# Splitting X into two fp32r parts and computing y from six fp32r products, with V0, V1, q and the reciprocals reordered

**Profile.** The page is one execution under the profiler, slowest core; times in us unless marked ns, Lnnn a source line. Parts: engine busy times, 40 slices in busy tenths (PEclk is TensorE's granted clock), DMA queues, the critical chain, the costliest instruction groups (busy, mean ns, idle before and its releaser), DMA issues.

```text
span 474.9 us, 18171 instructions
## 1 busy us (share of the span) xinstructions
PE 426.3 (90%) x7712; PEld 314.5 (66%) x7712; DVE 321.6 (68%) x578; ACT 278.3 (59%) x644; POOL 270.9 (57%) x260
## 2 busy tenths in 40 slices
PE   4798899899998999999998999999999899999992
PEld 1676667667676776767676677767667676776750
DVE  6555676667677676676766677576766767776765
ACT  8565655556656565665655565664656566565440
POOL 3344656464656656566663765667366465747570
PEclk9999999899999999999999999999999999999995
DMA  5643434445454455545445354444635444453322
GB/s 208 230 163 104 165 136 164 150 141 189 156 178 159 140 197 162 194 149 172 154 149 199 126 212 160 157 160 136 230 123 207 139 165 162 154 179 118 120 73 88
DMA packets 29383, 75.60 MB, mean 159 GB/s; under 512 B 4408, under 2 KB 8632, under 8 KB 29304
## 3 DMA queue, kind: packets, MB, share of 16 engines
q1 hardware_dynamic: 29304, 74.46, 45.2%
HBM read 51.70 MB, written 10.42 MB: 131 GB/s over the span
## 4 chain that ended last, share of the span: by engine, by line
PE 65%; DMA 12%; issue 10%; DVE 7%; ACT 2%; POOL 2%; SPq 1%; POOLq 0%; DVEq 0%
DMA rbs<-kept 12%; PE sc L923 11%; PE pv L945 6%; PE misc L819 5%; PE misc L854 5%; PE dn L956 5%; PE misc L829 5%; PE sc L931 5%; PE misc L820 4%; PE misc L821 4%; DVE Vz L686 4%; PE mx L913 2%; PE mx L909 2%; POOL mex L400 2%; PE misc L838 2%
## 5 line engine op out<-in xcount | busy, mean ns | idle before, releaser
L400 POOL TENSOR_TENSOR mex<-nmx,i2b 128x512 bf16<-128x512 bf16 x128 | 138.6, 1104 | 108.0 <-DVE nmx L701 108.0
L537 ACT ACTIVATE PT<-sc,nb 128x256 f32<-128x256 f32 x256 | 109.1, 475 | 106.7 <-PE sc L931 106.3
L701 DVE TENSOR_REDUCE nmx<-mx 128x8 bf16<-128x512 f32 x128 | 82.3, 685 | 22.6 <-PE mx L913 21.4
L923 PE MATMUL sc<-Qz,ks 64*64 64x128 f32 x2048 | 71.5, 278 | 1.5 <-DVE nmx L701 1.5
L923 PEld LDWEIGHTS sc<-Qz,ks 64*64 64x64 f32 x2048 | 55.9, 134 | 14.2 <-issue 14.2
L413 POOL TENSOR_TENSOR Odl<-On,Odh 128x512 fp32r<-128x512 f32 x30 | 38.3, 1275 | 34.4 <-DVE Odh L730 34.4
L956 PE MATMUL dn<-PT,third 128*32 128x128 f32 x1024 | 40.2, 274 | 7.7 <-issue 7.7
L945 PEld LDWEIGHTS pv<-PT,Vz 128*32 128x32 f32 x2048 | 31.6, 109 | 22.5 <-ACT PT L537 12.1
L281 POOL TENSOR_TENSOR Gl<-G,Gh 128x512 fp32r<-128x512 f32 x30 | 37.8, 1282 | 9.8 <-DVE Gh L737 9.8
L945 PE MATMUL pv<-PT,Vz 128*32 128x64 f32 x2048 | 42.2, 222 | 0.5 <-ACT PT L537 0.5
L408 POOL TENSOR_TENSOR R<-R,Y 128x512 f32<-128x512 f32 x30 | 38.3, 1278 | 5.6 <-DVE R L612 5.6
(11 more groups left out here) (110 smaller groups left out, 804.0 us busy)
## 6 DMA issues: line engine op xcount, KB each, us to landing
G<-g_in SPq DMA_DIRECT2D x16, 512.0 KB, 3.8
XT<-xT_in SPq DMA_DIRECT2D x16, 512.0 KB, 3.6
GT<-gT_in SPq DMA_DIRECT2D x16, 512.0 KB, 4.7
Qz<-qs SPq DMA_DIRECT2D x64, 128.0 KB, 2.6
X<-x_in SPq DMA_DIRECT2D x16, 512.0 KB, 3.5
maskb<-mask_in SPq DMA_DIRECT2D x16, 512.0 KB, 4.3
rbs<-kept SPq DMA_DIRECT2D x31, 256.0 KB
y_out<-R SPq DMA_DIRECT2D x15, 512.0 KB, 3.3
```

Of the source, the lines that this page charges most:

```text
L400: nc.gpsimd.tensor_tensor(mex[:, n % 2, r], nmx[:, n % 2, r, :, None].to_broadcast([C, 2 * HR, CH]), i2b[:, None, :].to_broadcast([C, 2 * ...
L537: nc.scalar.activation(PT[:, n % 2, c].rearrange("p (r a) q -> p r (a q)", r=RG), SC[:, :, C * c:C * c + C], ACT.Exp, bias=nb[:, col:col + ...
L701: nc.vector.tensor_reduce(nmx[:, n % 2, r, :], MX[r][:].rearrange("p (h k) -> p h k", k=CH), AX_X, ALU.max, negate=True).then_inc(mx_taken, 1)
L923: pe.matmul(SC[o, r, C * c:C * c + C], ks[k, par, tokens(s, c)], slots(Qz[par][k, :, tokens(s, c)], e), start=(c == 0), stop=False, skip_g ...
```

**Timings so far.**

| | us |
|---|---|
| three runs | 483.67, 480.75, 476.28 |
| profiled execution, its own time | 476.75 |
| its span (granted TensorE clock 0.986) | 474.9 |
| TensorE busy | 426.3 (90%) |
| VectorE busy | 321.6 (68%) |
| ScalarE busy | 278.3 (59%) |
| GpSimd busy | 270.9 (57%) |
| GpSimd `Odl` difference, 128x512, x30 | 38.3, 1275 ns each |
| ScalarE `Y` copy, 128x512, in the timeline | 0.59 each |
| an fp32r product of 512 columns, in the chain that ended last | 0.23 to 0.24 each |
| share of TensorE in the chain that ended last | 65% |
| share of the DMA `rbs<-kept` in it | 12% |

**Computes.**

```python
# layer 0, by batch; channels first
def xca(q, k, v):                        # 8 heads of 16 channels
    attn = softmax(einsum('bhni,bhnj->bhij', q, k) * scale)
    return einsum('bhnd,bhde->bhne', v, attn)
res_p2r = xca(heads(rgb, wq_rgb), heads(geo, wk_point), heads(geo, wv_point)) @ proj_p2r.T
res_r2p = xca(heads(geo, wq_point), heads(rgb, wk_rgb), heads(rgb, wv_rgb)) @ proj_r2p.T
y = (rgb + res_p2r).T + (geo + res_r2p).T
# layer 1: chunks of 64 tokens, 8 heads, q = k = v = ctx_4096
scores = einsum('bnqhd,bnkhd->bnhqk', qh, kh) * scale + where(mask > 0, 0, NEG)
out = einsum('bnhqk,bnkhd->bnqhd', softmax(scores), vh)
out = (out @ W_out.T + b_out).T * mask + y
return (out - mean(out)) * rsqrt(var(out) + 1e-5)    # over the 1024 tokens
```

**Modification.** X gets a high and a low fp32r part. ScalarE rounds it (`round_x`, two copies of 128x512) after the narrowing of k, and GpSimd makes the difference (`split_x`, two of 128x512) behind the spread of the maxima of the third group; X of the next batch is loaded once the split is done, no longer once y1 is made. VectorE splits both 128x128 matrices of y together, and each half of y is six fp32r products, where it was three and one fp32 product (two instructions). V0 is made ahead of M and evicted ahead of M's copy and ahead of `mask_rows`; V1 is evicted ahead of `normalise(before, 1)`; `narrow_q(at, 0)` follows its eviction; and the reciprocals are read back ahead of the load of XT and GT.

```diff
@@ -29,7 +29,7 @@
 ACT = mybir.ActivationFunctionType
 AX_X = mybir.AxisListType.X
 
-PLACE = {0: ["bo", "M", "V0", "k0", "k1"], 1: ["A", "V1", "q0", "S"], 2: ["QA", "wo0", "q1", "wo1", "PM"], 3: ["y0", "y1"]}
+PLACE = {0: ["bo", "V0", "M", "k0", "k1"], 1: ["A", "V1", "q0", "S"], 2: ["QA", "wo0", "q1", "wo1", "PM"], 3: ["y0", "y1"]}
 ORDER = [name for s in range(NQ) for name in PLACE[s]]
 FRONT = ["q0", "q1", "k0", "k1", "V0", "V1"]
 BACK = ["wo0", "wo1"]
@@ -103,8 +103,9 @@
         rs0 = sb("rs0", [C, 2])
         ET = sb("ET", [C, 2, C])
         QAsb = Asb
-        WYG, WYX = sb("WYG", [C, C]), sb("WYX", [C, C])
-        WYh, WYl = sb("WYh", [C, C], F32R), sb("WYl", [C, C], F32R)
+        WY = sb("WY", [C, 2, C])
+        WYh, WYl = sb("WYh", [C, 2, C], F32R), sb("WYl", [C, 2, C], F32R)
+        Xh, Xl = sb("Xh", [C, T], F32R), sb("Xl", [C, T], F32R)
 
         Y = sb("Y", [C, 2, T])
         qs = sb("qs", [C, T])
@@ -150,6 +151,7 @@
         maskb_in = sem("maskb_in")
         x_in, g_in, turned_in, rows_in = sem("x_in"), sem("g_in"), sem("turned_in"), sem("rows_in")
         g_high, g_split = sem("g_high"), sem("g_split")
+        x_high, x_split = sem("x_high"), sem("x_split")
         wy_high, wy_split = sem("wy_high"), sem("wy_split")
         misc_ready = [sem("misc_ready0"), sem("misc_ready1")]
         misc_out = [sem("misc_out0"), sem("misc_out1")]
@@ -334,11 +336,10 @@
                 back = at.b() >= 0 and at.b() > 0
                 if back:
                     keep_recips(before(at), 1)
+                    load_recips(before(at), 1)
                 if at.b() >= 0 and has_front(at):
                     wait_use(sp, misc_ready, at, "M", 1)
                     load_turned(at.b(1))
-                if back:
-                    load_recips(before(at), 1)
                 if more:
                     past(sp, mbias_ready, at, 1, 1, 1)
                     load_rows(at.b(2))
@@ -376,7 +377,7 @@
                     evicted(sp, at, "wo1")
                     load_mask(at.b())
                 if at.b() >= 0 and has_front(at):
-                    wait_use(sp, misc_ready, at, "y1", 1)
+                    past(sp, x_split, at, 2, 0, 2)
                     load_x(at.b(1))
             batches(body)
             sp.wait_ge(stored, 16 * B)
@@ -406,6 +407,12 @@
                 evicted(pool, at, f"wo{j}")
                 r = R[:, HALF * j:HALF * j + HALF]
                 nc.gpsimd.tensor_tensor(r, r, Y[:, nxt(at), HALF * j:HALF * j + HALF], ALU.add).then_inc(added, 1)
+
+            def split_x(at, j):
+
+                past(pool, x_high, at, 2, 0, j + 1)
+                cols = slice(HALF * j, HALF * j + HALF)
+                nc.gpsimd.tensor_tensor(Xl[:, cols], X[:, cols], as32(Xh[:, cols]), ALU.subtract).then_inc(x_split, 1)
 
             def split_od(at, j):
 
@@ -437,6 +444,8 @@
                 if not at.b() < 2:
                     root(before(at))
                 spread_max(at, 2)
+                split_x(at, 0)
+                split_x(at, 1)
                 if back:
                     split_od(before(at), 1)
                 spread_max(at, 3)
@@ -499,6 +508,13 @@
                 for e in range(2):
                     ins = nc.scalar.copy(v_home(nxt(at), j, 0, e), v_made(src, 0, e))
                 ins.then_inc(out_sem(at, f"V{j}"), 1)
+
+            def round_x(at, j):
+                past(act, x_in, at, 16, 0, 16)
+                if j == 0 and at.b() > 0:
+                    wait_use(act, misc_ready, before(at), "y1", 1)
+                cols = slice(HALF * j, HALF * j + HALF)
+                nc.scalar.copy(Xh[:, cols], X[:, cols]).then_inc(x_high, 1)
 
             def layer0(at, name):
                 src = take(act, at, name) if name != "S" else None
@@ -557,13 +573,16 @@
                 if back:
                     raw(before(at), 1)
                 exps(at, 0, 0, 1, 2, 3)
+                if more:
+                    evict_v(at, 0)
                 layer0(at, "M")
                 if more:
-                    evict_v(at, 0)
                     evict_k(at, 0)
                     evict_k(at, 1)
                     narrow_k(at, 0)
                     narrow_k(at, 1)
+                round_x(at, 0)
+                round_x(at, 1)
                 exps(at, 1, 0)
                 layer0(at, "A")
                 exps(at, 1, 1)
@@ -572,6 +591,7 @@
                 exps(at, 1, 2, 3)
                 if more:
                     evict_q(at, 0)
+                    narrow_q(at, 0)
                 layer0(at, "S")
                 raw(at, 0)
                 exps(at, 2, 0)
@@ -581,7 +601,6 @@
                     evict_q(at, 1)
                 exps(at, 2, 2, 3)
                 if more:
-                    narrow_q(at, 0)
                     narrow_q(at, 1)
                 exps(at, 3, 0, 1, 2)
                 layer0(at, "y0")
@@ -669,13 +688,12 @@
                     nc.vector.transpose(ET[:].rearrange("p a c -> p (a c)"), E0[:].rearrange("p a c -> p (a c)")).then_inc(l0_turned, 1)
                 if name == "PM":
                     src = take(dve, at, name)
-                    for w, dst in enumerate((WYG, WYX)):
-                        ins = nc.vector.tensor_tensor(dst[:], src[:, C * w:C * w + C], ident, ALU.add)
-                    ins.then_inc(out_sem(at, name), 1)
+                    nc.vector.tensor_tensor(WY[:], src[:, 0:2 * C].rearrange("p (w c) -> p w c", w=2),
+                                            ident[:, None, :].to_broadcast([C, 2, C]), ALU.add).then_inc(out_sem(at, name), 1)
                     evicted(dve, at, name)
-                    nc.vector.tensor_copy(WYh[:], WYG[:]).then_inc(wy_high, 1)
+                    nc.vector.tensor_copy(WYh[:], WY[:]).then_inc(wy_high, 1)
                     past(dve, wy_high, at, 1, 0, 1)
-                    nc.vector.tensor_tensor(WYl[:], WYG[:], as32(WYh[:]), ALU.subtract).then_inc(wy_split, 1)
+                    nc.vector.tensor_tensor(WYl[:], WY[:], as32(WYh[:]), ALU.subtract).then_inc(wy_split, 1)
             def front(at, name):
                 n, a = nxt(at), at
                 if name in ("V0", "V1"):
@@ -773,18 +791,17 @@
                     src = take(dve, at, "bo")
                     nc.vector.tensor_tensor(bo[:], src[:, 0:1], bcol[:, 2:3], ALU.add).then_inc(out_sem(at, "bo"), 1)
                 if more:
+                    front(at, "V0")
                     mask_rows(at)
-                if more:
-                    front(at, "V0")
                 if back and at.b(-2) >= 0:
                     norm(before(at))
                 if back and at.b(-2) >= 0:
                     scale_out(before(at))
                 maxima(at, 2)
+                if more:
+                    front(at, "V1")
                 if back:
                     normalise(before(at), 1)
-                if more:
-                    front(at, "V1")
                 layer0(at, "S")
                 if back:
                     high_od(before(at), 1)
@@ -814,9 +831,9 @@
         def _(pe):
             pe.wait_ge(first_in, 16)
 
-            def product(dst, wh, wl, th, tl, stop=True):
-
-                pe.matmul(dst[:], wh, th, start=True, stop=False)
+            def product(dst, wh, wl, th, tl, start=True, stop=True):
+
+                pe.matmul(dst[:], wh, th, start=start, stop=False)
                 pe.matmul(dst[:], wh, tl, start=False, stop=False)
                 return pe.matmul(dst[:], wl, th, start=False, stop=stop)
 
@@ -847,11 +864,11 @@
                     ins = pe.matmul(dst[:, C:2 * C], WV[:, 1, :], QAsb[:, 1, :], start=True, stop=True)
                 if name in ("y0", "y1"):
                     past(pe, g_split, at, 2, 0, 2)
-                    past(pe, x_in, at, 16, 0, 16)
+                    past(pe, x_split, at, 2, 0, 2)
                     past(pe, wy_split, at, 1, 0, 1)
                     cols = slice(HALF * int(name[1]), HALF * int(name[1]) + HALF)
-                    product(dst, WYh[:], WYl[:], Gh[:, at.par, cols], Gl[:, at.par, cols], stop=False)
-                    ins = pe.matmul(dst[:], WYX[:], X[:, cols], start=False, stop=True)
+                    product(dst, WYh[:, 0], WYl[:, 0], Gh[:, at.par, cols], Gl[:, at.par, cols], stop=False)
+                    ins = product(dst, WYh[:, 1], WYl[:, 1], Xh[:, cols], Xl[:, cols], start=False)
                 ins.then_inc(ready_sem(at, name), 1)
 
             def front(at, name):
```

**After the run.** New time over old: 0.9651, so faster.

The changed kernel takes 460.65 us (459.49 to 461.96, four runs) against 478.51 us before (475.06 to 483.67, four runs). The ratio is 0.9651, with a 95% interval of 0.9569 to 0.9733. One of the four runs before (483.67 us) is a slow one and is left out of the ratio, as are two (478.3 and 483.15 us) of the seven runs of the kernel before that stand beside the first four experiments; the medians of the others are 476.28 and 472.5 us. So the kernel is faster by 17.9 us against the median of all four, and by 15.6 us against 476.28. The time is inside the forecast range of 449 to 470 us, and 2.7 us above the 458 us that were named. The span of the profiled execution went from 474.9 to 459.0 us.

The account below looks back on a forecast made before the run. TensorE, busy for 90% of the span, was taken to bound the kernel. Terms of 5.7 + 7 + 8 + 5 - 5 = 21 us off 476 to 481 gave 458 us, 449 to 470 in 8 cases of 10.

Parts of the forecast that it names:

- V0 ahead of M: On TensorE, k1's wait behind V0's eviction: the evictions get the length of M, so its 5.7 us go.
- q0 narrowed early: ScalarE's last cast comes about 0.57 us sooner, covering the denominators' 0.5 us wait a batch: about 7 us.
- V1 ahead of the normalisation: S's wait behind V1's eviction: no longer behind slow reciprocals, about 0.4 us a batch stays, 8 of 14.4 us go.
- y in six fp32r products: In y, an fp32 product of 0.86 us becomes three of 0.23: 0.17 us, 32 times, 5 us saved.
- What GpSimd's new work costs: GpSimd's two differences, 2.55 us, push Odl to end near wo0's start: 0.2 to 0.4 us a batch lost, 3 to 6.
- slower beside VectorE: GpSimd's differences run slower, Odl and maxima spread late: TensorE waits 2 us a batch, 490 us; over 2% slower: 0.03.
- The sum: Whole kernel: 5.7 + 7 + 8 + 5 - 5 = 21 us off 476 to 481 us.

Follow-up runs that it names:

- the first four experiments: Whole change with GpSimd's difference cut to 8 columns, 444.89 us; order alone, 448.71 us; split of X alone, 478.21 us; whole change with that difference moved earlier, 447.12 us.

**Why the prediction was right, and the step that missed.**

**Main cause.** (S, QA and the other short names are the small products of `PLACE`; a stretch from S to QA runs from the start of one to that of the other on TensorE, as the mean of batches 1 to 13. A steady batch is one in which the reciprocals land in time.) The kernel is faster because TensorE, busy for 90% of the span before, lost three waits that recurred in every batch, and, in three of thirteen batches, a longer one for late reciprocals. The reordering does this: with the order alone changed, and X and y left as they were, the kernel took 448.7 us beside 473.95 us for the kernel before (ratio 0.949). The split of X into fp32r parts, alone, took 478.2 us beside the same 473.95 (ratio 1.011): it is no part of the gain, and in the whole change (460.65 us beside 478.51, ratio 0.965) it gives back about a third of what the order brings.

**V0 ahead of M, right.** The forecast was that V0's evictions would fit into the length of M and the 5.7 us of k1's wait for them would go, 0.38 us a batch. They went, and the stretch from the first group's scores to its outputs fell from 6.68 to 6.08 us, by 0.60: the waits, which hang on modelled ends of matmuls, had shown less than the stretch lost.

**q0 narrowed early, right.** ScalarE's last cast was what let the denominators start. The forecast was 0.5 us a batch; the stretch from the third group's outputs to the next scores fell from 1.73 to 1.21 us.

**V1 ahead of the normalisation, right in kind; two effects taken for one.** Forecast: about 0.4 us of waiting left in a batch, 8 of 14.4 us of S's wait gone, which is 0.53 us a batch. Measured: 3.8 us left in all, 0.25 us a batch, and A to S down from 3.23 to 2.45 us. In a steady batch it went from 2.97 to 2.45 us, so 0.52, which is the size forecast. The other 0.26 of the mean come from three of thirteen batches before, in which the reciprocals landed late and A to S took 3.97 to 4.31 us. The forecast named the slow return of the reciprocals as the one reason, and did not see that the two moves need each other. With the eviction behind the normalisation again, the kernel with the order alone took 458.6 us (ratio 0.969, beside 0.949 with both moves), and A to S 3.05 us. With the reciprocals read back late again it took 460.6 us (0.972): A to S stayed at 2.45 us, and S to QA grew from the 3.72 us of both moves to 4.37, because a normalisation that waits for its DMA then holds back S instead of V1.

**y in six fp32r products, right.** An fp32 product of 512 columns took 0.86 us of the chain and an fp32r one 0.23, so 0.34 us a batch were forecast; 0.32 came. By the Trainium skill (FP8 and Floating Point Precision, TensorE Precision Notes) a true fp32 product goes through the array four times; 0.86 against 0.23 agrees.

**What GpSimd's new work costs: the step that failed.** The forecast was a loss of 3 to 6 us, since GpSimd's two differences of X push back `Odl`, the low part of the attention output, and wo0, the output product, waits for it. TensorE hardly waited for `Odl` (0.8 us, once). It waited for ET, the transposed exponentials of the first layer, 12.1 us in all, and the stretch from S to QA grew by 0.91 us a batch (by 1.03 beside a steady batch, 3.58 to 4.61). The path leads through VectorE, which the sum held to be untouched: its normalisation of 0.69 us took 1.83 us where it started together with GpSimd's difference (219.46 and 219.47 us in one batch, and so in nearly every one), and the eviction of S and all of the first layer's softmax came behind it. In the forecast GpSimd and VectorE were two clocks side by side; "slower beside VectorE" stood there only for GpSimd, as the way to a slower kernel.

Two runs show that it is the meeting and not the added work or VectorE's new order. With the difference cut to 8 columns and all else kept, S to QA was 3.58 us and the kernel took 444.9 us. With the difference whole, but moved ahead of the spread of the third group's maxima so that it ends before the normalisation starts, S to QA was 3.71 us and the kernel took 447.1 us. In that place the split of X does no harm: ratio 0.946, beside 0.949 for the order alone, whose intervals overlap, so that what it gains there is not resolved by the times. In the traces a steady batch took 26.00 us in it and 26.12 with the order alone: y's products give 0.32 us, and S to QA and QA to PM take 0.20 of it back.

The Trainium skill (SBUF — State Buffer, Who interferes with whom) says that a VectorE instruction with two SBUF inputs contends with a GpSimd instruction that reads SBUF, and that the ports the two share are an exclusive lock. The trace agrees: 1.83 us is 0.69 us and a wait of 1.14, close to the 1.27 us of one difference, and the pair of differences grew from 2.5 to 2.97 us. In the kernel with the split alone the cast `Odh`, with one SBUF input, went from 0.42 to 1.16 us beside the difference; the same section says that a cast can enter a mode with two ports and then contends too, when its operands meet that mode's conditions. No run here looks into the ports or the mode themselves.

**The sum.** Forecast: 5.7 + 7 + 8 + 5 less 5, which is 21 us. Measured: 17.9 us, or 15.6 without the slowest of the runs before. The stretches of the mean batch say why it came out near: the order gave 1.90 us a batch where some 1.4 were forecast (0.38, 0.5 and 0.53), y gave 0.32, and the loss was 0.98 us (S to QA, and QA to PM) where 0.2 to 0.4 were forecast. Two errors of opposite sign, 0.5 and 0.7 us a batch, nearly cancelled, which was luck. Part of the first is lateness: a steady batch fell by only 0.85 us (27.75 to 26.90), and 4.9 us of the gain in the traces are what three batches with late reciprocals had cost in excess before. One of them held TensorE for 1.78 us, after which it was granted half its clock for 3.4 us. The time was in range; the reason for its largest loss was not in the forecast.

**What to carry to other kernels.**

Work that is put on GpSimd isn't free because GpSimd is idle: ask what VectorE runs in the same microsecond, and whether that has two SBUF inputs or is a cast from SBUF to SBUF. Moved ahead of the two spreads in front of it on GpSimd, the same difference cost 0.2 us a batch, less than the 0.32 that it bought; where it stood it cost 1.1, and took back a third of what the reordering gave.

Where an eviction stands behind an instruction that waits for a DMA, moving it ahead only hands the wait to the next eviction, unless the DMA is made early too. Look at what is now behind the waiting instruction before counting the gain.

Where a change has two parts, run each by itself: here one part alone gave more than the whole (ratio 0.949 against 0.965).

Look at single batches before a mean is explained. The split of X alone costs 0.24 us in every steady batch (27.75 to 27.99), and the mean shows 0.06, because the trace before happens to have more lateness in it.

**What the hardware showed that was not expected.**

The slowdown is large for its cause: the normalisation, an instruction of VectorE with two inputs in SBUF, went from 0.69 to 1.83 us, a factor of 2.7, beside GpSimd's fp32 differences, and a cast from 0.42 to 1.16 us.

What counts is how much of GpSimd's instruction is left when VectorE's starts. In four meetings the wait was 0.14 to 0.15 us less than that: 1.14 us of 1.29 left (the normalisation at the start of a difference), 0.73 of 0.87 (the cast, 0.4 us into a difference), 0.42 of 0.57 (the normalisation, 0.47 us into one of GpSimd's bf16 spreads, with the difference moved ahead) and 0.81 of 0.95 (the normalisation at the start of a spread, with the split alone, where it took 1.50 us). So the bf16 spreads hold it as well as the fp32 differences do. Two differences in a row did not hold the normalisation for both: it ended at 221.29 us, within the second, which ended at 222.44 and took 1.73 us instead of 1.27.

Other instructions of VectorE were not held at all. In the trace after, nearly all of them beside busy GpSimd instructions, the reduction of 128x256 from SBUF took 0.42 us each time (16 of them), the transpose of 128x256 in SBUF 0.42, the copies of V out of PSUM 0.43 (64), and the statistics of 128x512 from SBUF 0.68, where two that ran alone took 0.67.
